# Causal attention's first batch: most rows loaded in the block before, the last ones copied inside SBUF; the output weights' split and one projection placed ahead of the first steps

## The diff under test

In the mixer's last block SyncE now loads 224 rows of batch 0 into x0 before the last store, once the store of block 4 is also waited for; after the last store is issued it copies the 32 rows of batch 0 from the mixer's own tile into x0 with two SBUF-to-SBUF transfers, and does not wait for the store any more. The wait for it stands in the attention, ahead of the load of batch 1. The two pieces of wout are split before the key and value copies (ScalarE) and before the key transposes are copied (VectorE), not in steps 1 and 2. Unit 0 of batch 1 is projected before the first scores, not after them.

```diff
--- before.py
+++ after.py
@@ -885,6 +885,10 @@
         self.c_turned, self.c_copied, self.cc_done, self.sq_done = s("c_turned"), s("c_copied"), s("cc_done"), s("sq_done")
         self.conv_mm, self.ys_done, self.ot_done = s("conv_mm"), s("ys_done"), s("ot_done")
         self.stored = [s(f"stored{k}") for k in range(3)]
+
+    def last_stored(self):
+        m = NB - 1
+        return self.stored[m % 3], 32 * (m // 3 + 1)
 
     def ccy(self, h):
 
@@ -1132,9 +1136,10 @@
                 for k in range(2):
                     sp.wait_ge(stored[(NB - 2 - k) % 3], 32 * ((NB - 2 - k) // 3 + 1))
                 after.load_weights(sp)
+                sp.wait_ge(stored[(NB - 4) % 3], 32 * ((NB - 4) // 3 + 1))
+                after.load_x(sp)
                 store(NB - 1)
-                sp.wait_ge(stored[(NB - 1) % 3], 32 * ((NB - 1) // 3 + 1))
-                after.load_x(sp)
+                after.take_last(sp, xb[(NB - 1) % 3])
 
             @block.gpsimd
             def _(pool):
@@ -1516,6 +1521,27 @@
 SMALL = 229280
 
 
+class CausalAhead(Ahead):
+
+
+
+
+    def __init__(self, core, name, src, weights, size):
+        super().__init__(core, name, src, weights, size)
+        self.first_loaded = core.nc.alloc_semaphore(name=f"{name}_first_loaded")
+
+    def load_x(self, sp):
+        first = rows(self.src, 0)
+        late = 2 * HI * T
+        sp.dma_start(self.core.x0[:, 0, :], first[:, 0, :]).then_inc(self.first_loaded, 16)
+        sp.dma_start(self.core.x0[0:P - late, 1, :], first[0:P - late, 1, :]).then_inc(self.first_loaded, 16)
+
+    def take_last(self, sp, tile):
+        for t in range(T):
+            start = P - 2 * HI * (T - t)
+            sp.dma_start(self.core.x0[start:start + 2 * HI, 1, :], tile[0:P:B, t, :]).then_inc(self.first_loaded, 16)
+
+
 class FirstBatch:
 
 
@@ -1615,7 +1641,7 @@
         sp.wait_ge(self.norm.stored, 16 * B)
 
 
-def l1_attention(core, ahead, after, x, y, q_scale, k_scale):
+def l1_attention(core, ahead, after, x_stored, x, y, q_scale, k_scale):
     nc = core.nc
     with ExitStack() as ctx:
         sb = lambda n, s, dt=F32: ctx.enter_context(nc.sbuf_tensor(n, s, dt))
@@ -1713,6 +1739,7 @@
                 sp.dma_start(qs_row[:], q_scale.partition_broadcast(P)).then_inc(rows_loaded, 16)
                 sp.dma_start(ks_row[:], k_scale.partition_broadcast(P)).then_inc(rows_loaded, 16)
                 split.load(sp, 0, 4)
+                sp.wait_ge(*x_stored)
                 load(1)
                 split.load(sp, 4)
                 residual(0)
@@ -1836,8 +1863,10 @@
                     turned_q(0, t)
                 for r in range(2):
                     round_x(1, r)
+                split.round_hi(act, 6, 7)
                 for t in range(T):
                     keys(0, t)
+                split.round_hi(act, 7, 8)
                 for t in range(T):
                     values(0, t)
                 for b, u, g, n in steps():
@@ -1861,8 +1890,6 @@
                     exps(b, u, n, 1)
                     if g == 2 and b + 1 < B:
                         values(b + 1, 1)
-                    if n in (1, 2):
-                        split.round_hi(act, 5 + n, 6 + n)
                     if n == NG * (B - 1) - 1:
                         after.c_hi(act, (p_mm, 6 * B))
                         after.x_hi(act)
@@ -1956,6 +1983,7 @@
                     centre(0, t, 1)
                 for r in range(2):
                     lo_x(1, r)
+                split.take_lo(dve, 6, 8)
                 dve.wait_ge(set_up, 3)
                 for t in range(T):
                     turned_k(0, t)
@@ -1990,8 +2018,6 @@
                         statistics(b - 2)
                     if g == 1 and b >= 2:
                         norm.apply(dve, b - 2)
-                    if n in (1, 2):
-                        split.take_lo(dve, 5 + n, 6 + n)
                 last = NG * B - 1
                 lo_out(last - 2)
                 copy_pt(last - 1)
@@ -2021,7 +2047,10 @@
 
                 def turn_x(b, r, n=0):
                     in_spare(2 + r if b < 2 else 2, n, xl_done, 2 * b + r + 1)
-                    pe.wait_ge(x_loaded[b % 2], 16 * (b // 2) + 16)
+                    if b == 0:
+                        pe.wait_ge(ahead.first_loaded, 16 * 2 * T)
+                    else:
+                        pe.wait_ge(x_loaded[b % 2], 16 * ((b + 1) // 2))
                     for k in range(2):
                         for t in range(T):
                             kt = 2 * r + k
@@ -2138,11 +2167,12 @@
                     project(0, unit)
                 for t in range(T):
                     turn_k(0, t)
+                project(1, 0)
                 for b, u, g, n in steps():
                     if b == B - 1:
                         break
                     scores(b, u, g, n)
-                    if g < 3 and b + 1 < B:
+                    if g < 3 and b + 1 < B and n:
                         project(b + 1, 2 * g)
                     elif g == 3 and b:
                         if b == 1:
@@ -2925,7 +2955,7 @@
         to_kv = Ahead(core, "a1", x, kv_weights(wkT, wvT), 2 * D)
         to_attention = Ahead(core, "a2", x, qo_weights(wqT, woT), 2 * D)
         to_mixer = MixerAhead(core, "b", ctx_rev, ffn_weights(gateT, upT, downT), D, 3)
-        to_causal = Ahead(core, "d", between[2], qkvo_weights(wqkv, wout), 2 * D)
+        to_causal = CausalAhead(core, "d", between[2], qkvo_weights(wqkv, wout), 2 * D)
         to_cross = Ahead(core, "e", between[3], [rows(ctx, 0)], 2 * D)
         to_experts = Ahead(core, "f", between[4])
         constants(core, to_kv)
@@ -2940,9 +2970,10 @@
             core.clear()
             core.sems += cv.sems
             l0_mixer(core, to_mixer, to_causal, cv, between[0], between[2], gate_s, up_s, down_s)
+        core.sems = [s for s in core.sems if s not in cv.stored]
         core.clear()
         first_batch = FirstBatch(core, to_cross, gamma)
-        last_rows = l1_attention(core, to_causal, first_batch, between[2], between[3], q_scale, k_scale)
+        last_rows = l1_attention(core, to_causal, first_batch, cv.last_stored(), between[2], between[3], q_scale, k_scale)
         experts = ExpertWeights(core, to_experts, wr, br, wdn, bd, wup, bu)
         x_stored = l1_cross(core, to_cross, experts, first_batch, last_rows, between[3], ctx, between[4])
         l1_experts(core, experts, x_stored, between[4], out)
```

## The computation

```python
x = _layernorm(x + _L0_ffn_ref(x, ...))      # the mixer's second half
x = _layernorm(x + _L1_attn_ref(x, Wqkv, q_ln_scale, k_ln_scale, out_W))
...
def _L1_attn_ref(x, Wqkv, q_ln_scale, k_ln_scale, out_W):   # 16 heads of 32
    qkv = jnp.einsum('bsd,de->bse', x, Wqkv)
    q, k, v = jnp.split(qkv, 3, axis=-1)
    q = _layernorm_scale_only(q, q_ln_scale)
    k = _layernorm_scale_only(k, k_ln_scale)
    ...
    scores = jnp.einsum('bshd,bthd->bhst', q / jnp.sqrt(jnp.float32(HEAD_DIM)), k)
    scores = jnp.where(causal, NEG_INF, scores)
    attn = jax.nn.softmax(scores, axis=-1)
    ctx = jnp.einsum('bhst,bthd->bshd', attn, v)
    return jnp.einsum('bsd,de->bse', ctx.reshape(B, S, D_MODEL), out_W)
```

## Baseline

| what | value |
|---|---|
| time, median of 3 runs | 1953.1 us (1952.89 to 1957.74) |
| the profiled execution's own time | 1954.03 us |
| its span | 1952.2 us |
| TensorE (PE) busy | 1801.0 us, 92% |
| VectorE (DVE) busy | 1228.3 us, 63% |
| ScalarE (ACT) busy | 924.4 us, 47% |
| GpSimd (POOL) busy | 360.2 us, 18% |
| granted TensorE clock, mean | 0.983 |

### One profiled run, no edit

The page is one execution under the profiler, slowest core; times in us unless marked ns, Lnnn a source line. Parts: engine busy times, 40 slices in busy tenths (PEclk is TensorE's granted clock), DMA queues, the critical chain, the costliest instruction groups (busy, mean ns, idle before and its releaser), DMA issues. The chain is left out here.

```text
span 1952.2 us, 33114 instructions
## 1 busy us (share of the span) xinstructions
PE 1801.0 (92%) x12313; PEld 1476.9 (76%) x12313; DVE 1228.3 (63%) x2280; ACT 924.4 (47%) x2391; POOL 360.2 (18%) x405
## 2 busy tenths in 40 slices
PE   7989999999998789999999996889999889999976
PEld 6878889999896678888888886767777656566554
DVE  4455444444445765555546543778888788888857
ACT  2234333333334443333233222476666778888845
POOL 0000000000003111111111100233333424343225
PEclk9999999999999899999999998999999999999999
DMA  3132000000014231011011002201001566776432
GB/s 111 53 109 67 23 22 23 23 1 23 23 44 119 80 99 50 17 44 49 28 33 44 17 11 73 90 12 34 34 33 45 126 168 174 167 179 152 109 108 87
DMA packets 83854, 131.95 MB, mean 68 GB/s; under 512 B 9368, under 2 KB 25368, under 8 KB 83696
## 3 DMA queue, kind: packets, MB, share of 16 engines
q1 hardware_dynamic: 83696, 129.83, 23.5%
HBM read 75.19 MB, written 21.05 MB: 49 GB/s over the span
## 5 line engine op out<-in xcount | busy, mean ns | idle before, releaser
L2380 ACT ACTIVATE e_p<-e_s_ps,e_nb 128x512 f32<-128x512 f32 x256 | 174.7, 695 | 29.0 <-DVE e_nb L2430 29.0
L2430 DVE TENSOR_REDUCE e_nb<-e_s_ps 128x2 f32<-128x1024 f32 x128 | 155.7, 1217 | 38.9 <-PE e_s_ps L2509 38.1
L1815 ACT ACTIVATE p<-p,nb,rq 128x128 f32<-128x128 f32 (+1 forms) x256 | 137.0, 541 | 84.3 <-DVE nb L1918 84.3
L968 PE MATMUL yp<-ccy,toep 128*128 128x288 f32 x600 | 159.5, 414 | 6.0 <-ACT ccy L950 4.0
L2519 PE MATMUL e_t_ps<-ident,e_p 128*128 128x128 f32 x1024 | 145.2, 276 | 15.9 <-DVE e_pT L2437 9.5
L2519 PEld LDWEIGHTS e_t_ps<-ident,e_p 128*128 128x128 f32 x1024 | 113.2, 141 | 55.2 <-issue 45.3
L1305 DVE SCALAR_TENSOR_TENSOR hm<-gu_ps,us_col,sg 128x256 f32<-128x256 f32 x88 | 42.3, 481 | 174.9 <-ACT sg L1194 174.9
L80 PE MATMUL q_ps<-a_xt_hi,wq_hi 128*128 128x256 f32 x512 | 150.2, 293 | 1.2 <-PEq L365 1.2
L82 PE MATMUL q_ps<-a_xt_hi,wq_lo 128*128 128x256 f32 x512 | 144.6, 282 | 0.0
L81 PE MATMUL q_ps<-a_xt_lo,wq_hi 128*128 128x256 f32 x512 | 144.4, 282 | 0.0
L601 ACT ACTIVATE ex<-ex 128x512 f32<-128x512 f32 x64 | 40.5, 632 | 214.3 <-DVE ex L662 214.3
(11 more groups left out here) (327 smaller groups left out, 5173.4 us busy)
## 6 DMA issues: line engine op xcount, KB each, us to landing
toep<-padded_kernels SPq DMA_DIRECT2D x32, 256.0 KB, 3.6
qs<-e_xh SPq DMA_DIRECT2D x64, 128.0 KB, 2.5
qs<-e_xl SPq DMA_DIRECT2D x64, 128.0 KB, 2.5
ks<-e_ch SPq DMA_DIRECT2D x64, 128.0 KB, 2.5
ks<-e_cl SPq DMA_DIRECT2D x64, 128.0 KB, 2.6
x_after<-n_r SPq DMA_DIRECT2D x15, 512.0 KB, 3.0
x<-x_after SPq DMA_DIRECT2D x9, 512.0 KB, 4.7
x<-in_x SPq DMA_DIRECT2D x8, 512.0 KB, 4.0
```

Source lines behind the costliest of these rows:

```text
L968: last = pe.matmul(yp[:, lo % 2, 0:NCOL], self.toep[h % 2][:, (lo - li) * P:(lo - li + 1) * P], self.ccy(h)[:, li, 0:NCOL], start=(li == 0 ...
L1815: act.activation(p[n % 3][:, h, part[t]], p[n % 3][:, h, part[t]], ACT.Exp, bias=nb[i][:, t, h:h + 1], scale=rq[u][:, t:t + 1], accum_out= ...
L2380: act.activation(pr[i][:, a, :], s_ps[i][:, a, :], ACT.Exp, bias=nb[i][:, a:a + 1], accum_out=sums[t][:, j, q:q + 1]).then_inc(e_done, 1)
L2430: dve.tensor_reduce(nb[i][:], s_ps[i][:], AX.X, ALU.max, negate=True).then_inc(nb_done, 1)
```

## On the chip

The kernel needs nearly the same time, 0.23% less.

The changed kernel takes 1950.59 us (median of 14 runs, 1948.79 to 1955.15) beside 1954.9 us of the kernel before (14 runs, 1952.52 to 1959.08). The ratio of the means is 0.9977, with a 95% interval of 0.9969 to 0.9985: it is faster by about 4.5 us, half of the 8.7 us forecast. The spans of the two profiled executions are 1952.2 and 1948.2 us, 4.0 us apart, at mean granted clocks of 0.983 and 0.981.

What follows compares the result with a forecast made beforehand. TensorE carries the program, 92% busy, but idles where the change acts, waiting for batch 0 and, with VectorE, for wout's split. 2.3 + 3.2 + 3.7 + 0.8 - 1.3 = 8.7 us, so 1944.4 us, range 1941 to 1950.

Steps and rivals of the forecast that it cites:

- Wout's split: VectorE in attention steps 1 and 2: placing wout's two pieces earlier saves 3.2 us and 3.7 us.
- The hand-over: From the mixer's last store to the attention's first projection: x loaded earlier saves 2.3 us, not 3.
- the hold by the split: At the first projection: the first weights' split on ScalarE and VectorE holds it as much as x, so 2.3 us.
- The next block: The attention after the mixer: opens about 1.9 us earlier, as SyncE no longer waits for the store.
- The early unit: Unit 0 of batch 1 ahead of the first scores: they come about 1.3 us later, which VectorE doesn't give back.
- The gap on TensorE: TensorE's gap following wout's split in the attention: it goes, and with it a clock dip, put at 0.8 us.
- the clock's term: The clock dip with TensorE's gap after wout's split: its going was counted as a gain of 0.8 us.

Runs made afterwards that it cites:

- again: The changed kernel itself, with no edit, profiled once more: one time of 1953.91 us, span 1951.8.

## Looking back

### Why the prediction was right in direction and wrong in size

The kernel got faster, by about 4.5 us (interval 2.9 to 6.1) and not by 8.7. The main cause of the measured gain is the early split of wout: it takes 3.28 and 3.67 us out of steps 1 and 2 of the attention, and with it alone put back the time was 1957.23 us beside 1957.23 us of the kernel before (ratio 1.0007, 0.9997 to 1.0017), that is, the other parts of the change brought nothing that can be measured. Done alone in the kernel before, it gave a ratio of 0.9984 (0.9974 to 0.9993). By the traces the gain fell short because of the granted clock, which was forecast to give 0.8 us and took 2.87.

Below, step n runs from VectorE's masking of the scores of step n to that of step n + 1, and a unit is one of the projections on TensorE. Point by point:

- *Wout's split is worth 3.2 and 3.7 us in steps 1 and 2.* Right: 3.28 and 3.67 us in the changed kernel, and 6.95 us together also when this part was done alone.
- *The hand-over is worth 2.3 us, as the split of the first weights holds the projection as much as x does.* The early loading and the hold by the split were right, the size in part luck. Counted from the last scaling of the block before (the mixer, whose end this is called below), the transposes start 3.06 us sooner and the first projection 1.76 us. The next block, forecast to open 1.9 us earlier, opened 1.1 us earlier (ScalarE's first split 11.12 us after that scaling before, 10.04 now). The key copies come 2.58 us sooner against the trace of before; the 0.82 us beyond the projection's 1.76 go with the clock, which was low until 22.4 us after the scaling in that trace and until 18.9 us in the changed kernel. Against another trace with the old loading (wout's split alone), low until 19.5 us, the key copies come 1.57 us sooner.
- *The early unit costs 1.3 us.* The path was right: from the key copies to the first masking it took 4.03 us and not 2.64, 1.39 more. What the forecast left out is that TensorE, with its unit done early, waits 1.88 us for the masking behind the first scores, and that a low clock follows: the next unit takes 4.59 us and not 3.04, VectorE waits 0.40 us for it, and step 0 is 0.49 us longer. All four traces with the early unit have this fall, and none of the four without it. With the early unit taken out the masking of step 1 came 1.86 us sooner.
- *The gap on TensorE goes, and with it a dip of the clock, worth 0.8 us.* This is the step that failed; the 0.8 was put down without a row behind it. The wait of 4.94 us on TensorE in step 3 did go, but the clock fell to the lower level all the same, at the same distance from the mixer's end: 73.6 us before and 73.5 us after. The work is up to 7.7 us ahead by then, so the low stretch has another place. Before, it began while TensorE waited for the masking held up by wout's split, and covered the light work of step 3, transposes and no projection; steps 3 and 4 took 8.70 and 9.68 us, as in traces at the full clock, so there was nothing to win back. Now it covers the scores of step 4, 1.66 us and not 0.94 ahead of its masking, and its first projection, 5.19 us for a unit that takes 3.04. Steps 3 and 4 took 0.73 and 1.65 us more, in two executions alike. In the trace with TensorE's waits in step 3 filled with idle transposes the clock was full there and these steps took 8.71 and 9.68 us; in the one without the early unit, with the same waits left open, 8.70 and 9.69.

So the clock's term was not +0.8 but -0.49 - 0.73 - 1.65 = -2.87 us, beside what the clock gave in the hand-over, and the sum at the masking of step 5 is 2.58 + 6.95 - 1.39 - 2.87 = 5.27 us. Over the whole program there was no gain of clock either: its mean is 0.9803 over 14 runs of the changed kernel, and 0.9805 and 0.9800 over 27 and 13 runs of the kernel before.

The time itself fell outside the range for a second reason: 1944.4 us was counted from 1953.1 us, the median of three runs, and with more runs the kernel before stands at 1954.9 us.

Two things stay open, so the price of the low clock is shown in traces and not in medians. Taking the early unit out moved the trace 4.2 us forward at step 5, but the median only from a ratio of 0.9977 to 0.9973, whose intervals are 1.6 and 2.4 thousandths wide; runs of that kernel differ by 9.5 us, and one trace can't say how many of them have the low clock in steps 3 and 4. And with the waits of step 3 of the changed kernel filled these steps were short, but the median stayed where it was (ratio 0.9972); in the execution that was profiled another low stretch had fallen in step 2, ahead of the filling, and cost 1.45 us, so whether the filling keeps the clock up isn't shown.

### What to carry to other kernels

In these traces a stretch of low TensorE clock cost nothing while it lay over a wait and light work (steps 3 and 4 took 18.38 us), and began to cost when a removed wait brought scores and a projection into it (20.76 us): before counting a whole wait as gain, look up the granted clock where the work behind it will land. Work pulled ahead of the first operation that feeds another engine delayed that engine by what the old wait didn't cover, here 1.39 us of a unit of 2.6, and left a wait of 1.88 us behind it. And where runs of one kernel differ by several us, traces are compared from a mark just ahead of the change, not from the start of the span.

### What the runs showed of the hardware

In all eight traces whole slices at the boundary of the two blocks read a granted clock of 0.50 or 1.00, with other values only where a change falls inside. The Trainium skill, page "TensorE: Matmul & The Clock Gate", section "What's actually happening", gives the two levels, 1.2 and 2.4 GHz; the traces agree in the ratio: most matmuls of the unit at the low clock start 0.43 us apart, where 23 start in 5 us, 0.22 us apart, at the full one.

Unexpected was how well the falls repeat. Counted from the mixer's end, and read from slices of 1 us, the fall in step 0 comes 42.8 to 43.1 us on in the four traces that have it, and the one around step 3 comes 73.5 to 74.1 us on in five, whether or not the work had moved by 7 us (73.6 before, 73.5 changed, 73.5 again, 73.5 with wout put back, 74.1 with wout's split alone). The trace with filled waits fell at 56.7 us instead, and the two without the early unit had no fall in these steps. What sets that distance these runs don't show. The same waits of TensorE in step 3 (about 1.3, 2.1 and 1.0 us) came with a fall in the two traces of the changed kernel and in that of wout's split alone, and with none in the one without the early unit.

Runs of one kernel differ with the clock: over the 27 runs of the kernel before, a straight line through their spans (1950.7 to 1958.4 us) falls by 1.0 us for each 0.001 of mean granted clock (0.978 to 0.984), with a correlation of -0.80.
